# A four-layer graph network: dense matrices from one-hot windows two at a time, and four half buffers for the relation layer's gathers

### Which function is being tuned?

```python
# layer 0: weighted sum over edges
x = ln(x + segment_sum(edge_weight[:, None] * (x @ W0)[src], dst) + b0)
# layer 1: one of 8 relation matrices per edge
H = einsum('nd,rhd->nrh', x, W); msg = H[src, etype] + b[etype]
x = ln(x + ln(zeros.at[dst].add(msg) + x) * gamma + beta)   # "relation layer"
# layer 2: two mean-aggregations
h = relu(x @ Wself1 + (segment_sum(x[src], dst) / deg) @ Wneigh1 + b1)
x = ln(x + h @ Wself2 + (segment_sum(h[src], dst) / deg) @ Wneigh2 + b2)
# layer 3: attention over the same edges
```

### Which lines change?

In the weights loop ScalarE makes the second one-hot of two windows with two Abs and one Relu of 2 x 200 elements, and issues the Abs of the next pair ahead of the Relu. The one-hot buffers grow from three to four. VectorE takes over the second key of every fourth window from GpSimd. In the counts loop windows are handled in pairs: VectorE makes one of the four 128-wide one-hots of a pair and ScalarE the other three (three Abs, one Relu of 3 x 128), TensorE does the four matmuls of a pair into two halves of the same PSUM bank, and then VectorE does the two flushes. Staging slots for the stores grow from three to six. A pair's matmuls come after every second relation matmul. The gathered halves go round four buffers: two old ones and two in `hout`, which is free by then. The one-hot matrices of the relation steps keep their two buffers.

```diff
-HOTS = 3
+HOTS = 4
+PAIRS = 3
-CSLOTS = 3
+CSLOTS = 6
+        message = [rows[:, 0], rows[:, 1]] + [hout[:, p, :].rearrange("p (k f) -> p k f", k=HALF) for p in range(2)]
...
             for w in range(WN):
-                pool.wait_ge(weights_summed, w + 1)
-                nc.gpsimd.tensor_scalar(hot_key[:, w % HOTS, 1, :], ...).then_inc(second_key_hot, 1)
+                if w % 4 < 3:
+                    pool.wait_ge(weights_summed, w + 1)
+                    nc.gpsimd.tensor_scalar(hot_key[:, w % HOTS, 1, :], ...).then_inc(second_key_hot, 1)
...
             for it in range(HALVES):
-                if it >= 2:
-                    pool.wait_ge(half_done[1], it + 1)
+                if it >= 4:
+                    pool.wait_ge(half_done[1], it - 1)
...
# ScalarE, weights loop
-                for i in range(WSTEP):
-                    act.wait_ge(cell_hot, j * WSTEP + (i + 1))
-                    nc.scalar.activation(off_cell[:, i % 2, :], cell_no[:], ACT.Abs, ...).then_inc(cell_off, 1)
-                    act.wait_ge(cell_off, j * WSTEP + (i + 1))
-                    act.wait_ge(weights_summed, j * WSTEP + (i + 1))
-                    nc.scalar.activation(key_cell[:, i % HOTS, 1, :], off_cell[:, i % 2, :], ACT.Relu, ...).then_inc(cell_hot, 1)
+                for i in range(0, WSTEP, 2):
+                    act.wait_ge(cell_hot, j * (WSTEP // 2) + (i // 2 + 1))
+                    cells_apart(j * WSTEP + (i + 2), (i // 2 + 1) % PAIRS)
+                    act.wait_ge(cell_off, j * (WSTEP // 2) + (i // 2 + 1))
+                    act.wait_ge(weights_summed, j * WSTEP + (i + 2))
+                    nc.scalar.activation(key_cell[:, i % HOTS:i % HOTS + 2, 1, :], off_cell[:, i // 2 % PAIRS], ACT.Relu, ...).then_inc(cell_hot, 1)
...
# VectorE
             def make_weights(w, u):
-                V.tensor_scalar(hot_key[:, u, 0, :], ...)
+                for k in range(2 if u == 3 else 1):
+                    V.tensor_scalar(hot_key[:, u, k, :], ...)
                 V.tensor_scalar(key_cell[:, u, 0, :], ...).then_inc(keys_hot, 1)
...
-            def make_counts(w, u):
-                V.tensor_scalar(hot_lo[:, u, 0, :], ...)
-                for k in range(WK):
-                    last = V.tensor_scalar(hot_node[:, u, k, :], ...)
+            def make_counts(w, s_):
+                V.tensor_scalar(hot_lo[:, s_, 0, :], ...)
+                for v in range(2 * WK):
+                    last = V.tensor_scalar(hot_node[:, s_, v, :], ...)
                 last.then_inc(nodes_hot, 1)
-            def flush_counts(w, u, stores, i):
-                dve.wait_ge(counts_stored[u], stores)
-                dve.wait_ge(counts_added, w + (HOTS + 1))
-                dve.wait_ge(counts_flushed, w + 2)
-                V.scalar_tensor_tensor(count_stage[:, u, :], ..., aux[:, 0:CW], ALU.mult, ALU.add).then_inc(counts_flushed, 1)
+            def flush_counts(w, pair, u, stores):
+                dve.wait_ge(counts_added, pair + (PAIRS + 1))
+                dve.wait_ge(counts_stored[u // 2], stores)
+                for v in range(2):
+                    dve.wait_ge(counts_flushed, w + (v + 2))
+                    V.scalar_tensor_tensor(count_stage[:, u + v, :], ..., aux[:, v * 256:v * 256 + CW], ALU.mult, ALU.add).then_inc(counts_flushed, 1)
...
# TensorE, counts loop
-                def count_window(w, i):
-                    pe.wait_ge(nodes_hot, w + 1)
-                    pe.wait_ge(lo_hot, w + 2)
-                    pe.wait_ge(counts_flushed, w + 2)
-                    for k in range(WK):
-                        last = M.matmul(aux[:, 0:CW], hot_lo[:, i % HOTS, k, :], hot_node[:, i % HOTS, k, :], ...)
+                def count_pair(pair, i):
+                    pe.wait_ge(nodes_hot, pair + 1)
+                    pe.wait_ge(lo_hot, pair + 3)
+                    pe.wait_ge(counts_flushed, pair * 2 + 2)
+                    for v in range(2 * WK):
+                        last = M.matmul(aux[:, v // WK * 256:v // WK * 256 + CW], hot_lo[:, i % PAIRS, v, :], hot_node[:, i % PAIRS, v, :], ...)
                     last.then_inc(counts_added, 1)
-                with pe.Fori(0, WLOOPS) as j:
-                    for h in range(2):
+                with pe.Fori(0, WLOOPS // 2) as j:
+                    for h in range(4):
                         def between(k):
-                            for i in range(h * WPH + k, h * WPH + (WPH if k == HALF - 1 else k + 1)):
-                                count_window(j * (2 * WPH) + i, i)
+                            first = h // 2 * WPH + h % 2 * (HALF // 2)
+                            if k % 2:
+                                count_pair(j * (2 * WPH) + (first + k // 2), first + k // 2)
+                            if h % 2 and k == HALF - 1:
+                                count_pair(j * (2 * WPH) + (h // 2 * WPH + WPH - 1), WPH - 1)
```

More of the change, by code:

```diff
@@ L75 @@
 STEP_ROUNDS = -(-3 * SLOTS // 512)
-assert (CH - 1) // WK + QN <= WN and WFIRST + WLOOPS <= LOOPS and WN % WSTEP == 0 and P * CW == QD * NP
-assert WALL <= SLOTS and WSTEP % HOTS == 0 and WSTEP % WSLOTS == 0 and 2 * WPH % HOTS == 0 and 2 * WPH % CSLOTS == 0 and WN + 2 <= WALL
+assert CSLOTS == 2 * PAIRS and (CH - 1) // WK + QN <= WN and WFIRST + WLOOPS <= LOOPS and WN % WSTEP == 0 and P * CW == QD * NP
+assert WALL <= SLOTS and WSTEP % HOTS == 0 and WSTEP % WSLOTS == 0 and WPH % PAIRS == 0 and WSTEP % (2 * PAIRS) == 0 and 2 * WPH % CSLOTS == 0 and WN + 2 <= WALL
 GB = 5
@@ L229, in gnn_kernel @@
         weight_col = columns(part("prefix")[:, 0:WK * WALL])
[L230 removed]
+        hot_work = arena[:, starts["rows"]:starts["rows"] + sizes["rows"] + sizes["onehot"] + sizes["rel_bc"]]
         weight_stage = hot_work[:, 0:WSLOTS * CW].rearrange("p (u c) -> p u c", u=WSLOTS)
         hot_key = hot_work[:, 800:800 + HOTS * WK * P].rearrange("p (u j e) -> p u j e", u=HOTS, j=WK)
[L233 to L234 removed]
+        key_cell = hot_work[:, 1824:1824 + HOTS * WK * CW].rearrange("p (u j c) -> p u j c", u=HOTS, j=WK)
+        off_cell = hot_work[:, 3424:3424 + PAIRS * 2 * CW].rearrange("p (s v c) -> p s v c", s=PAIRS, v=2)
         weight_buf = [arena[:, k:k + NP] for k in (0, NP, starts["rows"], starts["rows"] + NP)]
@@ L337, in gnn_kernel @@
             "nodes_hot lo_off lo_hot counts_added counts_flushed group_counted group_reduced degrees_known")
-        counts_stored = [sem(f"counts_stored{u}") for u in range(CSLOTS)]
+        counts_stored = [sem(f"counts_stored{u}") for u in range(PAIRS)]
         counts_loaded = [sem(f"counts_loaded{u}") for u in range(ABUFS)]
         onehot_ready, half_done = (layers(n, 1, 4) for n in ("onehot_ready", "half_done"))
-        gathered = {a: pair(f"gathered{a}_") for a in (1, 4)}
+        gathered = {1: [sem(f"gathered1_{u}") for u in range(4)], 4: pair("gathered4_")}
         group_copied, block_turned, lhs_copied, product_ready, product_read = (
@@ L448, in _ @@
                     sp.dma_start(rel_tab[ds((i * GB + k) * P, P), :], h_slot[k]).then_inc(products_stored[k], 16)
-            for u in range(CSLOTS):
-                sp.nop().then_inc(counts_stored[u], 16)
+            for u in range(PAIRS):
+                sp.nop().then_inc(counts_stored[u], 32)
             with sp.Fori(0, WLOOPS) as j:
@@ L454, in _ @@
                     sp.wait_ge(counts_flushed, j * (2 * WPH) + (i + 3))
-                    sp.dma_start(count_tab[:, ds(place[i] * CW, CW)], count_stage[:, i % CSLOTS, :]).then_inc(counts_stored[i % CSLOTS], 16)
+                    sp.dma_start(count_tab[:, ds(place[i] * CW, CW)], count_stage[:, i % CSLOTS, :]).then_inc(counts_stored[i // 2 % PAIRS], 16)
             sp.wait_ge(half_done[1], 2 + HALVES)
-            for u in range(CSLOTS):
-                sp.wait_ge(counts_stored[u], 16 * (1 + WN // CSLOTS))
+            for u in range(PAIRS):
+                sp.wait_ge(counts_stored[u], 32 * (1 + WN // CSLOTS))
             for a in (2, 3):
@@ L636, in _, with cells_apart @@
             nc.scalar.activation(rstd[:, 0:1], ones[:, 0:1], ACT.Abs)
-            act.nop().then_inc(cell_hot, 1)
-            with act.Fori(0, WN // WSTEP) as j:
-                for i in range(WSTEP):
-                    act.wait_ge(cell_hot, j * WSTEP + (i + 1))
-                    nc.scalar.activation(off_cell[:, i % 2, :], cell_no[:], ACT.Abs, bias=cell_col[:, 1, ds(j * WSTEP + i, 1)]).then_inc(cell_off, 1)
-                    act.wait_ge(cell_off, j * WSTEP + (i + 1))
-                    act.wait_ge(weights_summed, j * WSTEP + (i + 1))
-                    nc.scalar.activation(key_cell[:, i % HOTS, 1, :], off_cell[:, i % 2, :], ACT.Relu, bias=ones[:, 0:1], scale=-1.0).then_inc(cell_hot, 1)
+            act.nop().then_inc(cell_hot, 2)
+            def cells_apart(w, s_):
+                for v in range(2):
+                    last = nc.scalar.activation(off_cell[:, s_, v, :], cell_no[:], ACT.Abs, bias=cell_col[:, 1, ds(w + v, 1)], scale=-1.0)
+                last.then_inc(cell_off, 1)
```

(97 more changed lines are left out.)

35 lines of the change are left out of this document (17 added, 18 removed).

### What does the profiler show before the change?

The page is one execution under the profiler, slowest core; times in us unless marked ns, Lnnn a source line. Parts: engine busy times, 40 slices in busy tenths (PEclk is TensorE's granted clock), DMA queues, the critical chain, the costliest instruction groups (busy, mean ns, idle before and its releaser), DMA issues.

```text
span 4107.2 us, 76850 instructions
## 1 busy us (share of the span) xinstructions
PE 2878.1 (70%) x13590; PEld 2162.0 (53%) x13591; DVE 2974.2 (72%) x8766; ACT 1574.6 (38%) x3618; POOL 2328.1 (57%) x2461
## 2 busy tenths in 40 slices
PE   0888888888965666666666653979578760678775
PEld 0555555554434444444444443868467750577774
DVE  6788888886054777777777755940599971799988
ACT  0788888884012555555555531010100000222221
POOL 2677777774017666665666661000277777777774
PEclk9999999999985555555555556979676755677776
DMA  5222222225632333333333332737277763466663
GB/s 113 78 94 94 93 95 94 94 94 214 245 132 69 112 113 113 112 112 112 113 112 112 112 96 109 279 130 277 61 239 239 239 215 124 144 196 192 193 192 111
DMA packets 363616, 582.09 MB, mean 142 GB/s; under 512 B 63089, under 2 KB 285967, under 8 KB 357233
## 3 DMA queue, kind: packets, MB, share of 16 engines
q1 hardware_dynamic: 297736, 443.21, 31.8%
q0 software_dynamic: 53680, 109.61, 10.5%
q10 hardware_dynamic: 12144, 28.65, 1.9%
HBM read 368.84 MB, written 212.39 MB: 142 GB/s over the span
## 4 chain that ended last, share of the span: by engine, by line
POOL 22%; PE 19%; ACT 19%; DVE 18%; issue 17%; DVEq 2%; DMA 2%; ACTq 1%; SPq 1%; POOLq 0%
POOL arena L572 18%; ACT arena L644 9%; ACT arena L641 9%; PE aux L1300 7%; DVE arena L899 6%; DVE T L1040 3%; PE acc L1389 3%; PE acc L1364 3%; POOL arena L566 3%; PE acc L1278 2%; PE acc L1351 1%; DVE arena L892 1%; DMA count_tab<-arena 1%; DVEq L899 1%; ACTq L641 1%
## 5 line engine op out<-in xcount | busy, mean ns | idle before, releaser
L572 POOL DMA_INDIRECT arena<-key_tab,idx_src x808 | 820.8, 1016 | 718.3 <-DMA key_tab<-Y 459.3
L566 POOL DMA_INDIRECT arena<-rel_tab,idx_rel x806 | 788.9, 979 | 722.3 <-PE acc L1278 260.3
L1374 PE MATMUL acc<-arena 128*128 128x200 f32 x3168 | 751.8, 359 | 115.4 <-ACT arena L644 3.4
L556 POOL TENSOR_SCALAR arena<-T,arena 128x128 f32<-128x128 f32 x792 | 673.0, 850 | 222.6 <-PE acc L1374 189.7
L1374 PEld LDWEIGHTS acc<-arena 128*128 128x128 f32 x3168 | 509.3, 190 | 358.0 <-ACT arena L644 357.9
L1278 PE MATMUL acc<-arena 128*128 128x128 f32 x1612 | 536.1, 448 | 157.9 <-DMA arena<-rel_tab,idx_rel 78.6
L1300 PE MATMUL aux<-arena 128*128 128x200 bf16 x1584 | 393.4, 351 | 320.1 <-DVE arena L899 318.4
L1278 PEld LDWEIGHTS acc<-arena 128*128 128x128 f32 x1612 | 425.8, 331 | 205.2 <-issue 195.6
L899 DVE SCALAR_TENSOR_TENSOR arena<-arena,src_block,aux 128x200 f32<-128x200 f32 x792 | 333.5, 421 | 257.9 <-PE aux L1300 229.1
L668 ACT ACTIVATE arena<-arena,ones 128x128 bf16<-128x128 bf16 x792 | 317.8, 401 | 393.8 <-PE aux L1300 368.2
L862 DVE SCALAR_TENSOR_TENSOR arena<-arena,src_block,acc 128x200 f32<-128x200 f32 x792 | 334.5, 422 | 108.0 <-PE acc L1374 79.0
(11 more groups left out here) (287 smaller groups left out, 3331.3 us busy)
## 6 DMA issues: line engine op xcount, KB each, us to landing
weight_tab<-arena SPq DMA_DIRECT2D x792, 100.0 KB, 1.7
count_tab<-arena SPq DMA_DIRECT2D x792, 100.0 KB
arena<-count_tab SPq DMA_DIRECT2D x24, 3200.0 KB, 10.4
arena<-rel_rows SPq DMA_DIRECT2D x101, 512.0 KB
arena<-lo_rows SPq DMA_DIRECT2D x100, 512.0 KB, 4.5
arena<-weight_tab SPq DMA_DIRECT2D x24, 1600.0 KB, 7.6
stash<-arena ACTq DMA_DIRECT2D x50, 512.0 KB
T<-stash SPq DMA_DIRECT2D x50, 512.0 KB, 3.7
```

The source lines that it names most:

```text
L556: nc.gpsimd.tensor_scalar(hot_key[:, w % HOTS, 1, :], cell_no[:, 0:P], key_col[:, 1, w:w + 1], weight_col[:, 1, w:w + 1], ALU.is_equal, AL ...
L566: nc.gpsimd.indirect_dma_start(rows[:, it % 2, k, :], None, rel_tab.rearrange("n (r f) -> (n r) f", r=R), bass.IndirectOffsetOnAxis(ap=idx ...
L572: nc.gpsimd.indirect_dma_start(rows[:, p, k, :], None, key_tab, bass.IndirectOffsetOnAxis(ap=idx_src[:, t:t + 1], axis=0)).then_inc(gather ...
L1374: last = M.matmul(acc[:, i % WSLOTS * 512:i % WSLOTS * 512 + CW], hot_key[:, i % HOTS, k, :], key_cell[:, i % HOTS, k, :], start=k == 0, s ...
```

### What were the times without the change?

| what | value |
|---|---|
| time, median of 3 runs | 4106.67 us |
| profiled execution: time, and its span | 4109.05 us, 4107.2 us |
| weights loop, from its first matmuls to the first load of its result | 117.70 to 984.01 us |
| relation layer and counts loop, from the first gather to the end of the last relation matmuls | 1221.37 to 2495.72 us |
| granted TensorE clock, 110 to 1020 us / 1200 to 2450 us | 0.99 / 0.51 |
| TensorE matmul busy in those two stretches | 784.58 of 910 us / 792.95 of 1250 us |
| VectorE busy in those two stretches | 757.66 of 910 us / 923.89 of 1250 us |
| gather issue (L566), one / all | 0.979 us / 788.9 us busy, 722.3 us idle before |
| count flush (L899), one | 0.421 us |

### What was expected?

ScalarE's serial Abs and Relu, then VectorE, were taken to bind the weights loop, and flushes, matmuls, handovers and stops the counts loop; 4107 - 95 - 163 - 35 = 3814 us, predicted as 3825 for new waits, range 3745 to 3925 us.

### What happened to the run time?

New time over old: 0.9151, so faster.

The changed kernel takes 3756.34 us against 4106.11 us before: a ratio of 0.9151, 95% interval [0.9135, 0.9166], 350 us less. The profiled execution has a span of 3755.0 us.

What follows compares the result with a forecast made beforehand.

Steps and rivals of the forecast that it cites:

- Weights loop: Loop of 792 windows: two Abs issued ahead and one wide Relu take it from 1.09 to 0.97 us per window, 95 us less.
- VectorE binding afterwards: Weights loop: VectorE's round of 0.85 us, plus about 0.07 for an extra key every fourth window, then sets the pace.
- the waiting for stores: Weights loop: a little more waiting for stores, within the 0.97 us expected per window.
- Counts loop: Relation layer's loop of 18-window iterations: pairs take an iteration from 25.7 to 22 us, 44 x 3.7 = 163 us less.
- 3 us of stops: Counts loop: stops expected to stay in each iteration beside nine pairs' 19 us, making 22 us.
- the gathers' waits of up to 3.95 us: Counts loop before: gathers waiting for one of two buffers, named among the stops above an undisturbed 1.20 us per window.
- The staging slots: Counts loop before: places are read for 3.74 us while three slots last 3.6 us, named among the stops.
- Ends of the layer: Before and behind the counts loop: gathers no longer wait for buffers, some 35 us less.
- The way to the other side: Counts loop: matmuls queue at clock 0.51, 2.8 us per pair; weights loop bound by stores; about 4165 us; slower: 0.03.

### Why was the prediction right, and where it was not?

The measured time was 3756 us against a forecast of 3825 us; 350 us were gained and 281 expected. The main mechanisms were right; one named stop, the size of one term and half of a small one were not.

**The cause.** Two serial rounds were each made once for two windows. In the weights loop it was ScalarE's Abs, its wait and its Relu; with these alone put back to one window at a time the loop went from 728 back to 867 us, and the kernel took 3894.66 us in place of 3756.34. In the counts loop it was the round between TensorE and VectorE over the one PSUM tile. With single windows, but with the new buffers and slots, the stretch took 1233.7 us, and with pairs 1067.3: 166 of its 207 us. Of these 166 us, 18 come back when VectorE again makes the 128-wide one-hot that the pairs hand to ScalarE. The rest of the 207 us is 20 us for six staging slots and 21 to 25 us for four gather buffers.

**Weights loop: right in mechanism, too small.** The forecast had ScalarE setting 1.09 us per window before and VectorE binding afterwards, at 0.85 plus 0.07 us; the loop ran at 728.1 / 792 = 0.92 us, with VectorE busy for 724.66 of 728.11 us. The term that was mis-sized is the waiting for stores, put at 0.05 us per window: it hardly came (VectorE idled 3.6 us in the whole loop before its flushes). 95 us were forecast, 138 measured. Nor did the forecast see that VectorE's extra key is itself a cost: with GpSimd making every key the loop took 701 us.

**Counts loop: the sum near, two of its stops misjudged.** Forecast were 22 us per iteration, nine pairs of 2.1 us and 3 us of stops, and 163 us less; measured were 21.6 us, nine of 2.13 and 2.4 of stops, 44 x 4.1 = 180 us less. The 3 us of stops had no working behind them, so that they came near is in part luck. And the forecast named the gathers' waits of up to 3.95 us as a stop of the old loop, and they were none: with four buffers and single windows the loop kept its pace (491 flushes in 700 us against 490), and GpSimd waited for buffers as long as ever, 165 us of these 700 against 162. It waited because TensorE was behind, not the other way round. The staging slots, also named as a stop, were worth 20 us in all, 0.45 us per iteration. What was left of 25.7 after 18 x 1.20 = 21.6 us had mostly another source: VectorE's one-hots for the relation steps and TensorE's start of a half of relation steps, where it reads block numbers and idles some 1.1 us (61.3 us in 55 times with single windows and six slots). Each comes twice per iteration and holds up the one serial round. With six slots and four buffers an iteration of single windows took 700 / 499 x 18 = 25.3 us, so 3.7 us of stops remained, and pairs brought them to 2.4.

The one-hots cost the same with pairs as before, as one place of each trace shows. Before, from flush to flush took 2.23 us where they came in, 1.03 more than undisturbed:

```profile
1806.68 0.42 DVE L899 SCALAR_TENSOR_TENSOR arena<-arena,src_block,aux 128x200 f32<-128x200 f32 x1 [0.25 <-PE aux L1300]
1807.03 1.42 DVE L845 TENSOR_TENSOR arena<-iota_row,rel_col 128x256 f32<-128x256 f32 x4
...
1808.91 0.41 DVE L899 SCALAR_TENSOR_TENSOR arena<-arena,src_block,aux 128x200 f32<-128x200 f32 x1
```

In the changed kernel it is 3.19 us, from 1521.91 to 1525.10, or 1.06 more than the 2.13 of an undisturbed pair. What fell are the stops at the starts of halves: with single windows and six slots the rounds there were longer than undisturbed ones by 0.88 and 0.51 us (mean of the loop's iterations), with pairs by 0.46 and 0.14. So of the pairs' 166 us some (2.40 - 2.13) x 396 = 107 us are the shorter round (two single windows took 2.40 us, a pair 2.13), and about 1.24 x 44 = 55 us are stops that cost less, some 11 of them by a higher TensorE clock (last section). This split is worked out from the traces, not run.

**Ends of the layer: half right.** 35 us were forecast for gathers that no longer wait before and behind the loop. Before the loop there was no such wait: from the first gather to the first count flush took 81.4 us before and 81.9 us after, and GpSimd issued its gathers there without a stop with two buffers too. Behind the loop the gain came: from the last count flush to the end took 63.3 us before and 38.0 us after, as 26 gathers were left at that flush in place of 45. Taking two of the four buffers away cost 25 us with pairs; adding them gave 21 us with single windows.

**The way to the other side did not come.** Two relation matmuls and four matmuls of a pair were to queue up between flushes at the low clock, at 2.8 us per pair. In the trace the relation matmuls run while VectorE flushes: TensorE's own work per pair fits, and it still waits for the flushes 264 us of 860 in the loop. The granted clock there was 0.61 and not 0.51, but pairs at the lower level take 2.13 us too.

### What carries over to other kernels?

Where two engines hand one tile to and fro, count the round, not the busy shares: two results per round save the handovers of one. Stops that come at fixed places need not shrink with it: here one kind cost 1.0 us each before and after. An engine that waits long for a buffer may only be ahead of a slower one; before more buffers are credited with that wait, look for a wait of the consumer for that data. Here there was none in the loop, and two more buffers left the wait as long as it was. When work is moved between engines, ask which one sets the pace once the first limit is gone: the key that VectorE took over landed on the engine that then bound the loop.

### What did the runs show of the hardware?

The same key operation on GpSimd (128 x 128, fp32) took 0.85 us on average before and with ScalarE unpaired, 1.03 us in the changed kernel, and 0.89 us where GpSimd made every key; VectorE was busy nearly all the time in both of the last two (724.66 of 728.11 us, 698.16 of 702), and its own key operation took 0.349 and 0.386 us. The Trainium skill, "GPSIMD Engine Reference", section "1. Specifications", says that the SBUF interfaces are shared with VectorE, with contention where VectorE works in a 2-port mode or reads two SBUF inputs. The changed durations fit contention of that kind; whether VectorE's instructions here are of that kind no run shows.

The granted TensorE clock between 1350 and 2050 us was 0.50 in all three kernels with single windows, and 0.60 to 0.62 in every one with pairs, though TensorE is busy for about the same time (455.26 of 700 us before, 449.14 after). The lower of its two levels is 1.2 GHz, and with pairs short parts of the loop ran at 2.4. That is a difference between the kernels beside the edits, so it could carry part of the gain; the trace of the changed kernel says how much. Of 395 rounds from pair to pair 85 had all or most of their matmuls at the higher level, where a pair's four matmuls took 0.52 us in place of 0.85. In 39 of these rounds VectorE was making one-hots of a relation step, and they took 3.2 us at either level, as here:

```profile
1521.91 0.98 DVE L915 SCALAR_TENSOR_TENSOR arena<-arena,src_block,aux 128x200 f32<-128x200 f32 x2 [0.22 <-PE aux L1317]
...
1522.81 1.46 DVE L860 TENSOR_TENSOR arena<-iota_row,rel_col 128x256 f32<-128x256 f32 x4
...
1522.95 0.52 PE L1317 MATMUL aux<-arena 128*128 128x200 bf16 x4 [0.37 <-DVE arena L915]
...
1525.10 0.96 DVE L915 SCALAR_TENSOR_TENSOR arena<-arena,src_block,aux 128x200 f32<-128x200 f32 x2
```

The other 46 were 0.2 to 0.35 us shorter than rounds at the lower level in the same place of the iteration. Together that is, as an estimate from these means, about 11 us of the 182 that the loop gained.
